# Two graph layers on one core: the order of work within a destination tile, and where its node projection stands

## The chip, the cores and the metric

The kernel runs on one core of a Trainium2 chip. The metric is the time of one execution on the device in microseconds (us); lower is better. Each kernel is timed in several runs, and one further execution is recorded by the hardware profiler. The engines are TensorE (PE; its weight loads are shown as PEld), VectorE (DVE), ScalarE (ACT), GpSimd (POOL) and SyncE (SP, which here only issues DMAs).

## The reference

The graph has N = 6250 nodes of D = 128 features and E = 200000 edges, sorted by destination, each of one of 200 types. Two layers follow each other, each with a residual and a layer norm:

```python
# layer 0: attention over the incoming edges of each node
hs = h[src]
a = hs @ Ws.T + h[dst] @ Wd.T + emb_rel[etype] @ Wr.T
e = leaky_relu((a @ attn_fc2_w.T)[:, 0], 0.01)
w = exp(e - segment_max(e, dst)[dst])
agg = segment_sum((w / segment_sum(w, dst)[dst])[:, None] * hs, dst)
agg = where(deg[:, None] > 0, agg, h)
x1 = layernorm(x + agg + h @ loop_weight)

# layer 1: two relational steps, the same edges, norm = deg ** -0.5
self_msg = where(in_deg == 0, h @ W_el, h @ W_sl)
msg = (rel_embed[etype] + h[src]) @ W_r
h = rrelu(segment_sum(msg, dst) * norm + self_msg)   # twice, other weights
out = layernorm(x1 + h)
```

## The kernel before, in words

The nodes are cut into NT = 50 tiles of TN = 125. A tile t's edges are a window of 128 x 33 edges of the sorted list. Because a tile's result x1 is complete once its own edges are done, the first relational step is begun within the same loop: for every tile the kernel also counts, for each pair of a source node and a destination node, the edges between them (a matrix AT of 50 blocks of 125 x 125, kept in HBM as `counts`) and multiplies these counts with the projected nodes. A second part behind the loop does the rest of the first step and the whole second step from the stored counts (L830).

Each engine has its own program, a loop over t in `act_fast`, `pe_fast`, `dve_fast`, `pool_fast` and `sp_fast`. An engine does its operations in the order in which they are written; between engines there are only semaphores. So the order of the calls in these five loops is the order of the work. For tile t from 1 on it is:

- GpSimd (L499 to L517) issues 33 gathers of 128 source rows each into one of two buffers `rows[:, t % 2]`. It may begin tile t when TensorE has finished the accumulation of tile t - 2 (semaphore `acc_c`).
- VectorE begins with `weights(t)` (L1007 to L1026): it waits for the gathers of the tile, adds the score terms (L1011), scans for each destination's maximum (L1013, L1014), has TensorE transpose the ends (L751, L752), scans over the row of 128 (L1017, L1018), sends the result through TensorE again (L756, L757) and forms z (L1022 to L1026). ScalarE then takes the exponential (L599) and scales 33 one-hot blocks with it (L605), and TensorE multiplies each with the gathered rows (L764): the attention sum of the tile.
- Meanwhile VectorE does `prepare_wide(t + 1)` (L963 to L978: the tables from which TensorE's `terms(t + 1)` makes the next tile's score terms) and the one-hot tables of two of the five counting batches, `batch(t, 0)` and `batch(t, 1)` (L1075 to L1087; the tables themselves are written by the helper `paired` at L983).
- TensorE, after the attention sum, does `terms(t + 1)`, then `row(t - 1)` (L725 to L733): t products of the counts of tile t - 1 with the projected nodes of all tiles so far, and two for the types. Then come batches 0 and 1 (L711), `types(t + 1)` (L687 to L695: 33 products each with the first 128 and the other 72 types, from the tables `hotb` and `toh`), the transpose `x1_in(t)` (L719), batch 2, the projection `x1_node(t)` of x1 by three weight matrices (L723), batches 3 and 4.
- VectorE, after its two batches, waits for `row(t - 1)` and adds it up in `row_sum(t - 1)` (L1067 to L1073), closes the attention sum and the variance in `finalize(t)` (L1028 to L1041), writes the next tile's node and type tables in `prepare_edges(t + 1)` (L987 to L1000; `hotb` and `toh`, also written at L983), finishes x1 in `normalise(t)` (L1043 to L1048), writes the tables of batches 2 and 3, takes the projection in `node_in(0, t)` (L1050 to L1059), writes the table of batch 4, and ends with `node_out(0, t)` (L1061 to L1065) and `terms(t + 1)` (L1002 to L1005).
- ScalarE copies what TensorE leaves in its accumulators: the terms, each batch (L533), the types (L548, L549), the transposed x1 (`node_t`, L572), two parts of the projection (`node_a`, L580 and L583) and the rest of the split of the projected nodes (`node_b`, L588). `roots(t)` (L567) takes the square roots that `normalise` needs. `node_in` waits for `node_a`, `node_b` for `node_in`, `node_out` for `node_b`; only then (`hs_ready`) may the next `row` run.
- SyncE issues the loads of the lists for tile t + 2, the broadcast lists, the terms' way through HBM, and the stores of x1 and of the counts, each behind its semaphore.

The wait that holds a tile for its gathers, the first of them on VectorE, is this:

```python
v.wait_ge(s("gath%d" % q), 16 * C * (t // 2 + 1))
v.tensor_tensor(u[:], rows[:, q, :, D], dr[:], ALU.add).then_inc(s("u_done"), 1)
```

Of the kernel before, what the change touches and what calls it, by code (L numbers as in the profile page):

```python
# [17 lines left out]
NT = N // TN  # L18
# [22 lines left out]
BT = TG // JB  # L41
# [84 lines left out]
def build(nc, x, src, dst, etype, emb_rel, loop_w, fc_w, fc2_w, rel_emb, W_r, W_sl, W_el, out):  # L126
    ctx = ExitStack()
    with ctx:
# [213 lines left out]
        def seq(*key):  # L342
            return SEQ[key]
# [191 lines left out]
        def act_fast(act):  # L535
# [59 lines left out]
            for t in range(NT):  # L595
                if t + 1 < NT:
                    self_in(t + 1)
                act.wait_ge(s("z_ready"), t + 1)
                act.activation(wexp[:, 0:C], z[:, 0:C], ACT.Exp).then_inc(s("w_ready"), 1)  # L599
                act.wait_ge(s("w_ready"), t + 1)  # L600
# [7 lines left out]
                if t == 0:  # L608
                    roots(0)
                    types(1)  # L610
                    for b in range(NGB):
                        n = seq("idx", b)
                        act_evac(act, n, idx[:, b * GB:(b + 1) * GB, :], bank[4 + n % NBK][:, :].rearrange("p (m g) -> p g m", g=GB))
                    for j in range(BT):
                        batch(0, j)
                    node_t(0)
                    node_a(0, 0)
                    node_b(0, 0)
                else:
                    for j in range(2):  # L620
                        batch(t, j)
                    roots(t)
                    if t + 1 < NT:
                        types(t + 1)
                    node_t(t)
                    batch(t, 2)
                    node_a(0, t)
                    batch(t, 3)
                    node_b(0, t)
                    batch(t, 4)  # L630
            node_t(NT)
            for t in range(NT):
                if t + 1 < NT:
# [21 lines left out]
        def pe_fast(pe):  # L655
# [90 lines left out]
            for t in range(NT):  # L746
# [36 lines left out]
                else:  # L783
# [2 lines left out]
                    if t + 1 < NT:  # L786
                        types(t + 1)
                    x1_in(t)
                    batch(t, 2)
                    x1_node(t)  # L790
                    for j in range(3, BT):
                        batch(t, j)
            row(NT - 1)

            pe.wait_ge(s("ev"), len(SEQ))
# [137 lines left out]
        def dve_fast(v, link):  # L933
# [73 lines left out]
            def weights(t):  # L1007
# [5 lines left out]
                link(v.tensor_tensor_scan(lf[:], Kx[:, 0:C], u[:], 0.0, ALU.add, ALU.max))  # L1013
                v.tensor_tensor_scan(lm_in[:, ::-1], Kx[:, C:0:-1], lf[:, ::-1], 0.0, ALU.add, ALU.max).then_inc(s("th_ready"), 1)  # L1014
                v.scalar_tensor_tensor(le[:], u[:], 0.01, u[:], ALU.mult, ALU.max)
                v.wait_ge(s("th_ps"), t + 1)
                v.tensor_tensor_scan(XY[0:1, 0, :], full[0:1, 0, :], bank[0][0:1, 0:P], 0.0, ALU.add, ALU.max)  # L1017
                link(v.tensor_tensor_scan(XY[0:1, 1, ::-1], full[0:1, 1, ::-1], bank[0][0:1, P:2 * P][:, ::-1], 0.0, ALU.add, ALU.max))  # L1018
                v.tensor_tensor(cfb[0:1, 0, 1:P], XY[0:1, 0, 0:P - 1], rowl[0:1, 0:P - 1], ALU.add)
                v.tensor_tensor(cfb[0:1, 1, 0:P - 1], XY[0:1, 1, 1:P], rowl[0:1, 0:P - 1], ALU.add).then_inc(s("cf_ready"), 1)  # L1020
                v.wait_ge(s("cf_ps"), t + 1)
                link(v.tensor_copy(cc[:], bank[0][:, 2 * P:2 * P + 2]))  # L1022
                link(v.scalar_tensor_tensor(M[:], FS[:], cc[:, 0:1], lm_in[:], ALU.add, ALU.max))
# [87 lines left out]
            for t in range(NT):  # L1111
                more = t + 1 < NT
# [3 lines left out]
                if t == 0:  # L1116
# [12 lines left out]
                    for j in range(BT):  # L1129
                        batch(0, j)  # L1130
                    normalise(0)
                    node_in(0, 0)
                else:
                    for j in range(2):
                        batch(t, j)
                    row_sum(t - 1)
                    finalize(t)
                    if more:
                        prepare_edges(t + 1)
                    normalise(t)  # L1140
                    for j in range(2, 4):
                        batch(t, j)
                    node_in(0, t)
                    batch(t, 4)
                node_out(0, t)
                if more:
                    terms(t + 1)
            row_sum(NT - 1)
            v.wait_ge(s("row_read"), NT)

# [596 lines left out]
```

## Time and profile before

| what | before |
|---|---|
| median of 3 runs | 3038.66 us (3036.94 to 3043.57) |
| the profiled execution | 3049.69 us |
| its span from first to last instruction | 3047.8 us |
| mean granted clock of TensorE | 0.866 of full speed |
| first score operation of tile 0, of tile 49 (L1011) | 103.36 us, 2290.41 us |
| end of the last `row` in the tile loop (L733) | about 2340.5 us |
| busy: PE, DVE, POOL, ACT | 76%, 65%, 52%, 41% of the span |

All times within the execution count from the first instruction. The loop over the tiles runs from about 100 to 2340 us, the part behind it to the end. A busy share is an average over both parts, and the second one is TensorE's almost alone; what sets a tile's length has to be read from the waits and from single tiles. In a row of the timeline the first two numbers are start and duration, then engine, line, operation, what is written from what, the count of merged instructions, and in brackets the idle time of the engine ahead of it with what ended it.

### The profile page before, as it was taken

How to read it: one execution, taken by the hardware profiler on the slowest of the kernel's cores; microseconds unless marked ns; L12 is line 12 of the kernel's file. 1: busy time of each engine (PE TensorE's matmuls, PEld its weight loads, DVE VectorE, ACT ScalarE, POOL GpSimd, SP SyncE). 2: the span in 40 equal slices, each digit the busy share in tenths (PEclk: the TensorE clock that was granted, in tenths of full speed). 3: DMA queues.
4: the chain of work that ended last, by engine and by line, in shares of the span. 5: the costliest groups of instructions: out<-in, count | busy, mean ns of one | idle time of the engine just before them, and what ended most of it. 6: DMA issues, size and time to landing. Idle time of an engine off the chain costs nothing.

```text
span 3047.8 us, 48173 instructions
## 1 busy us (share of the span) xinstructions
PE 2305.9 (76%) x17758; PEld 1889.7 (62%) x17758; DVE 1996.2 (65%) x4272; ACT 1246.6 (41%) x3413; POOL 1588.2 (52%) x1674
## 2 busy tenths in 40 slices
PE   1567667767677767767776777767778999999998
PEld 0456555556555656655665666656666886777776
DVE  7788888887777778777777776677763236222232
ACT  1355555555545545554554554545543123000000
POOL 3777777777777776676667666666640000000000
PEclk6688888888788878888888888878889999999999
DMA  6555554554545444444444444444423554555554
GB/s 186 157 160 142 157 163 140 163 162 144 152 140 162 134 153 143 148 142 134 155 130 139 153 128 134 144 129 137 127 85 126 172 183 128 187 189 203 197 191 168
DMA packets 182336, 463.72 MB, mean 152 GB/s; under 512 B 86080, under 2 KB 114040, under 8 KB 162273
## 3 DMA queue, kind: packets, MB, share of 16 engines
q1 hardware_dynamic: 126746, 345.50, 33.3%
q0 software_dynamic: 53600, 114.24, 15.6%
q8 instruction: 143, 2.34, 0.3%
q10 hardware_dynamic: 1752, 0.86, 0.1%
q14 instruction: 95, 0.78, 0.1%
HBM read 362.61 MB, written 97.84 MB: 151 GB/s over the span
## 4 chain that ended last, share of the span: by engine, by line
PE 52%; DVE 22%; POOL 10%; issue 6%; ACT 5%; DMA 5%; SPq 1%; ACTq 0%; DVEq 0%; POOLq 0%
PE bank L830 14%; PE bank L764 13%; DVE arena L983 10%; POOL arena L515 10%; PE bank L731 7%; PE bank L692 5%; DMA arena<-counts 4%; PE bank L694 3%; PE bank L711 3%; ACT arena L533 2%; PE bank L723 1%; PE bank L810 1%; ACT arena L605 1%; PE bank L682 1%; DMA wlp<-n_L_gnn_loop_weight_dram 1%
## 5 line engine op out<-in xcount | busy, mean ns | idle before, releaser
L515 POOL DMA_INDIRECT arena<-rows,srcw x1650 | 1568.5, 951 | 641.6 <-issue 494.2
L533 ACT ACTIVATE arena<-bank 128x500 bf16<-128x500 f32 (+3 forms) x960 | 471.8, 536 | 463.9 <-PE bank L711 355.1
L830 PE MATMUL bank<-arena 125*125 125x384 bf16 x3725 | 627.1, 327 | 23.6 <-DMA arena<-counts 22.1
L830 PEld LDWEIGHTS bank<-arena 125*125 125x125 bf16 x3725 | 507.4, 137 | 146.2 <-issue 30.8
L764 PE MATMUL bank<-arena 128*125 128x130 f32 x3300 | 502.9, 325 | 89.2 <-ACT arena L605 89.2
L764 PEld LDWEIGHTS bank<-arena 128*125 128x125 f32 x3300 | 493.2, 229 | 93.5 <-ACT arena L605 93.4
L983 DVE TENSOR_TENSOR arena<-bank,idx 128x2500 bf16<-128x2500 bf16 x500 | 537.6, 1134 | 3.0 <-PE bank L711 1.2
L711 PE MATMUL bank<-arena 128*128 128x250 bf16 x2500 | 378.5, 286 | 175.7 <-DVE arena L983 94.7
L605 ACT ACTIVATE arena<-arena,wexp 128x128 f32<-128x128 bf16 x1650 | 487.4, 386 | 1.7
L711 PEld LDWEIGHTS bank<-arena 128*128 128x128 bf16 x2500 | 225.3, 102 | 321.0 <-ACT arena L533 140.1
L692 PE MATMUL bank<-arena 128*128 128x125 bf16 x1650 | 179.8, 308 | 296.4 <-DVE arena L983 296.4
L692 PEld LDWEIGHTS bank<-arena 128*128 128x128 bf16 x1650 | 167.8, 147 | 310.4 <-DVE arena L983 310.4
L960 DVE TENSOR_TENSOR arena<-arena,bank 128x4224 bf16<-128x4224 int16 x150 | 344.1, 2350 | 1.7
L1154 DVE SCALAR_TENSOR_TENSOR arena<-bank,norm,arena 125x128 f32<-125x128 f32 x99 | 34.6, 350 | 423.6 <-PE bank L833 302.6
L731 PE MATMUL bank<-arena 125*125 125x384 bf16 x1275 | 217.9, 328 | 0.5 <-ACT arena L533 0.5
L548 ACT ACTIVATE arena<-bank 128x125 bf16<-128x125 f32 x50 | 13.9, 278 | 492.7 <-PE bank L694 483.5
L731 PEld LDWEIGHTS bank<-arena 125*125 125x125 bf16 x1275 | 170.0, 136 | 42.7 <-issue 11.3
L639 ACT ACTIVATE rstd<-mv,epst 125x1 f32<-125x1 f32 x50 | 14.7, 294 | 437.7 <-DVEq L1193 437.7
L983 DVE TENSOR_TENSOR arena<-bank,et 128x6600 bf16<-128x6600 bf16 x50 | 179.2, 3583 | 0.0
L1055 DVE SCALAR_TENSOR_TENSOR arena<-bank,iso,slt 125x128 f32<-125x128 f32 x100 | 34.8, 348 | 183.5 <-ACT slt L583 183.3
L1071 DVE SCALAR_TENSOR_TENSOR arena<-bank,norm,arena 125x128 f32<-125x128 f32 x50 | 17.5, 350 | 193.5 <-PE bank L733 193.5
L694 PE MATMUL bank<-arena 128*72 128x125 bf16 x1650 | 123.4, 244 | 0.0
(232 smaller groups left out, 2172.6 us busy)
## 6 DMA issues: line engine op xcount, KB each, us to landing
arena<-counts SPq DMA_DIRECT2D x124, 812.5 KB, 5.6
counts<-arena SPq DMA_DIRECT2D x50, 1562.5 KB
arena<-dst SPq DMA_DIRECT2D x50, 1056.0 KB
arena<-etype SPq DMA_DIRECT2D x50, 1056.0 KB
arena<-rows,srcw POOLq DMA_INDIRECT x1650
edge_terms<-arena SPq DMA_DIRECT2D x200, 12.4 KB
xt<-in_x_dram SPq DMA_DIRECT2D x50, 62.5 KB
dense_input<-arena SPq DMA_DIRECT2D x50, 62.5 KB
```

What stands on the lines that cost most here:

```text
L515: pool.indirect_dma_start(out=rows[:, q, c, :], out_offset=None, in_=rows0, in_offset=bass.IndirectOffsetOnAxis(ap=srcw[:, q, c:c + 1], ax ...
L533: act.activation(o, i, ACT.Copy).then_inc(s("ev"), 1)
L605: act.activation(hot[:, n % RING, :], hotb[:, c, :], ACT.Copy, scale=wexp[:, c:c + 1]).then_inc(s("wm"), 1)
L692: pe.matmul(bank[3][:, 0:TN], toh[:, c, 0:P], hotb[:, c, 0:TN], start=(c == 0), stop=(c == C - 1))
L694: r = pe.matmul(bank[3][0:R2, TN:2 * TN], toh[:, c, P:R], hotb[:, c, 0:TN], start=(c == 0), stop=(c == C - 1))
L711: r = pe.matmul(b_[:, (gi - 2 * i) * CW:(gi - 2 * i + 1) * CW], ohl[:, sl, gi * GC + c, :], ohm[:, sl, gi * GC + c, :], start=(c == 0), st ...
L731: pe.matmul(o, AT[0:TN, h, :], hs0[0:TN, h, :], start=(h == 0), stop=False)
L764: r = pe.matmul(bank[2][0:TN, 0:D + 2], hot[:, n % RING, 0:TN], rows[:, q, c, 0:D + 2], start=(c == 0), stop=(c == C - 1))
L830: r = pe.matmul(o, ring[0:TN, m % RD, h - h0, :], hs[k][0:TN, h, :], start=(h == first), stop=(h == last - 1))
L960: return v.tensor_tensor(out_.rearrange("p (j t) -> p j t", t=2), list_.rearrange("p (j t) -> p j t", t=2), two[:, None, :].broadcast_to(s ...
L983: return v.tensor_tensor(hot_.rearrange("p c (j t) -> p c j t", t=2), iotap[:, 0:w].rearrange("p (j t) -> p j t", t=2)[:, None, :, :].broa ...
L1055: v.scalar_tensor_tensor(acc[0:TN, t, :], b_[0:TN, 0:D], iso[0:TN, t:t + 1], slt[0:TN, n % 2, :], ALU.mult, ALU.add)\
```

## The change

Three things are reordered; no operation is added or taken away, and no buffer changes.

- VectorE: `prepare_edges(t + 1)` now stands ahead of `row_sum(t - 1)` and `finalize(t)`; the table of batch 2 is written ahead of `normalise(t)`, those of batches 3 and 4 behind it.
- TensorE: batches 2, 3 and 4 follow each other, and the projection `x1_node(t)` comes behind them at the end of the tile. ScalarE's `node_a` follows likewise.
- The steps behind the projection go into the next tile: `node_in(0, t - 1)` into `weights(t)` ahead of the wait for the transposed ends, `node_out(0, t - 1)` into `weights(t)` ahead of the wait for the second pass through TensorE, and ScalarE's `node_b(0, t - 1)` ahead of the exponential. The last tile's are written behind the loop.

```diff
@@ act_fast
             for t in range(NT):
                 if t + 1 < NT:
                     self_in(t + 1)
+                if t >= 1:
+                    node_b(0, t - 1)
                 act.wait_ge(s("z_ready"), t + 1)
...
                     node_a(0, 0)
-                    node_b(0, 0)
...
                     node_t(t)
-                    batch(t, 2)
+                    for j in range(2, BT):
+                        batch(t, j)
                     node_a(0, t)
-                    batch(t, 3)
-                    node_b(0, t)
-                    batch(t, 4)
+            node_b(0, NT - 1)
             node_t(NT)
@@ pe_fast
                     x1_in(t)
-                    batch(t, 2)
+                    for j in range(2, BT):
+                        batch(t, j)
                     x1_node(t)
-                    for j in range(3, BT):
-                        batch(t, j)
@@ dve_fast, weights
                 v.scalar_tensor_tensor(le[:], u[:], 0.01, u[:], ALU.mult, ALU.max)
+                if t >= 1:
+                    node_in(0, t - 1)
                 v.wait_ge(s("th_ps"), t + 1)
...
                 v.tensor_tensor(cfb[0:1, 1, 0:P - 1], XY[0:1, 1, 1:P], rowl[0:1, 0:P - 1], ALU.add).then_inc(s("cf_ready"), 1)
+                if t >= 1:
+                    node_out(0, t - 1)
                 v.wait_ge(s("cf_ps"), t + 1)
@@ dve_fast, loop
                     normalise(0)
-                    node_in(0, 0)
                 else:
                     for j in range(2):
                         batch(t, j)
+                    if more:
+                        prepare_edges(t + 1)
                     row_sum(t - 1)
                     finalize(t)
-                    if more:
-                        prepare_edges(t + 1)
+                    batch(t, 2)
                     normalise(t)
-                    for j in range(2, 4):
+                    for j in range(3, BT):
                         batch(t, j)
-                    node_in(0, t)
-                    batch(t, 4)
-                node_out(0, t)
                 if more:
                     terms(t + 1)
+            node_in(0, NT - 1)
+            node_out(0, NT - 1)
             row_sum(NT - 1)
```

## Rows read from the trace of the kernel before

**Rows 1.** The page's first part: busy time and share of each engine.
```profile
PE 2305.9 (76%) x17758; PEld 1889.7 (62%) x17758; DVE 1996.2 (65%) x4272; ACT 1246.6 (41%) x3413; POOL 1588.2 (52%) x1674
```

**Rows 2.** Waits of the whole run: engine, line, awaited; us in total, times, longest.
```profile
PE bank L692 <- DVE arena L983: 296.4, 50, 6.5
...
DVE arena L1071 <- PE bank L733: 193.5, 47, 14.3
DVE arena L1055 <- ACT slt L583: 183.3, 54, 4.4
...
POOL arena L515 <- PE bank L764: 124.4, 28, 8.0
```

**Rows 3.** GpSimd's gathers grouped by line, 115 to 1064.7 us, then 1109 to 2254 us.
```profile
L515 POOL DMA_INDIRECT arena<-rows,srcw x759 | 718.4, 946 | 231.4 <-issue 230.4 <-PE bank L764 0.9
...
L515 POOL DMA_INDIRECT arena<-rows,srcw x825 | 780.6, 946 | 367.4 <-issue 243.9 <-PE bank L764 123.5
```

**Rows 4.** Timeline of tile 45, first scan to types: start, duration, engine, line.
```profile
2101.92 0.41 DVE L1017 TENSOR_TENSOR_SCAN XY<-full,bank 1x128 f32<-1x128 f32 x1 [2.11 <-PE bank L752]
...
2105.34 9.75 ACT L605 ACTIVATE arena<-arena,wexp 128x128 f32<-128x128 bf16 x33
...
2114.53 4.29 DVE L983 TENSOR_TENSOR arena<-bank,idx 128x2500 bf16<-128x2500 bf16 x4
...
2118.24 7.53 PE L731 MATMUL bank<-arena 125*125 125x384 bf16 x45
...
2126.13 0.35 DVE L1071 SCALAR_TENSOR_TENSOR arena<-bank,norm,arena 125x128 f32<-125x128 f32 x1 [7.31 <-PE bank L733]
...
2129.13 0.27 DVE L990 TENSOR_SCALAR dl<-dstw,thr 128x66 bf16<-128x66 int32 x1
2129.25 0.39 PE L711 MATMUL bank<-arena 128*128 128x250 bf16 x2 [0.30 <-ACT arena L533]
...
2131.93 3.58 DVE L983 TENSOR_TENSOR arena<-bank,et 128x6600 bf16<-128x6600 bf16 x1
...
2135.57 3.65 PE L692 MATMUL bank<-arena 128*128 128x125 bf16 x33 [5.93 <-DVE arena L983]
...
2136.47 4.28 DVE L983 TENSOR_TENSOR arena<-bank,idx 128x2500 bf16<-128x2500 bf16 x4
...
2139.01 2.11 PE L694 MATMUL bank<-arena 128*72 128x125 bf16 x33
```

**Rows 5.** Timeline of the end of tile 45 and the first scan of tile 46.
```profile
2142.62 0.81 PE L723 MATMUL bank<-wall,nT 128*125 128x384 f32 x2
...
2144.11 0.35 DVE L1055 SCALAR_TENSOR_TENSOR arena<-bank,iso,slt 125x128 f32<-125x128 f32 x1 [3.35 <-ACT slt L583]
2144.38 0.28 DVE L1059 TENSOR_TENSOR tmp<-bank,arena 125x128 f32<-125x128 f32 x1
...
2146.81 1.04 PE L711 MATMUL bank<-arena 128*128 128x250 bf16 x8 [1.83 <-DVE arena L983]
...
2148.15 0.39 PE L711 MATMUL bank<-arena 128*128 128x250 bf16 x2 [0.30 <-ACT arena L533]
...
2149.21 0.41 DVE L1017 TENSOR_TENSOR_SCAN XY<-full,bank 1x128 f32<-1x128 f32 x1 [1.03 <-PE bank L752]
```

**Rows 6.** Timeline of GpSimd: first gather of tile 1, last gather of tile 8.
```profile
115.06 0.94 POOL L515 DMA_INDIRECT arena<-rows,srcw  x1 [0.30 <-issue]
...
444.32 0.94 POOL L515 DMA_INDIRECT arena<-rows,srcw  x1 [0.30 <-issue]
```

**Rows 7.** Timeline of VectorE: first score operation of tile 8 and of tile 49.
```profile
448.23 0.21 DVE L1011 TENSOR_TENSOR u<-arena,dr 128x33 f32<-128x33 f32 x1 [1.18 <-DMA arena<-rows,srcw]
...
2290.41 0.21 DVE L1011 TENSOR_TENSOR u<-arena,dr 128x33 f32<-128x33 f32 x1
```

**Rows 8.** Busy time by stretch: length, PE, PEld, DVE, ACT, POOL, clock, DMA share, GB/s.
```profile
200.00:738.00 538.00, 375.42 (x3333) 310.76 (x3333) 441.93 (x875) 302.98 (x819) 406.97 (x430) 0.85 0.52 154
...
1670.00:2290.00 620.00, 459.90 (x3777) 379.69 (x3776) 444.13 (x877) 304.86 (x824) 387.03 (x409) 0.84 0.43 128
```

## Prediction, made before the changed kernel was run

> **What bounds the kernel now.** I read the page's busy shares first, then the waits of the whole run, then the work of the tile loop by stretches, then single tiles on the timeline. The busy shares [rows 1] name no bound: TensorE stands highest at 76%, GpSimd at 52%. The waits say where the loop loses time [rows 2]. TensorE waits 50 times, 5.9 us on average, before L692, the types of the next tile, for the one-hot tables that VectorE writes at L983. VectorE itself waits 47 times, 193.5 us together, before L1071 for the end of the row's accumulation (L733), and 54 times, 183.3 us, before L1055 for ScalarE's L583. These are three links of one ring. Row's accumulation on TensorE, row_sum and finalize on VectorE, then prepare_edges on VectorE, then types on TensorE: while one works the other stands.
>
> The fourth wait is the one that decides the size of the result. GpSimd waits only 28 times for TensorE (L764), 124.4 us in the whole run [rows 2]. Everything else in its time is issue work: from 115 to 1064.7 us it sent 759 gathers of 33 per tile, busy 718.4 us with 231.4 us between them, so (718.4 + 231.4) / 759 = 1.2514 us each and 41.30 us for a tile's 33 [rows 3]. Over the later stretch the busy time of one is the same, 946 ns, and the space between two is 243.9 us over some 800 of the 825, 0.30 us; only there come the waits for buffers, 123.5 us of the 124.4 [rows 3]. So GpSimd has no idle time until tile 24 and 123.5 us after it. A tile cannot start its scores before its 33 gathers have landed (the wait at L1010), so **41.30 us per tile is a floor** that the order of the other engines cannot move.
>
> **The ring of a late tile before.** Tile 45, from its first scan (L1017, 2101.92) to that of tile 46 (2149.21), takes 47.29 us [rows 4, 5]. In it VectorE has finished the tables of batches 0 and 1 at 2114.53 + 4.29 = 2118.82 and then waits 7.31 us; the row's 45 products begin at 2118.24, and with the two relation products row_sum can start at 2126.13. Row_sum and finalize end at 2129.13, 3.0 us later, prepare_edges' last table at 2131.93 + 3.58 = 2135.51, and types, which TensorE could have begun at 2129.25 + 0.39 = 2129.64, begin at 2135.57 [rows 4]: 5.93 us lost. One row product costs (2126.0 - 2118.24) / 47 = 0.165 us, so the same ring is about 0.165 us shorter for each tile further ahead.
>
> **The change, part by part.**
>
> *prepare_edges ahead of row_sum.* Nothing is added or taken away. Its operations last from 2129.13 to 2135.51 for the tables, 6.38 us, and 0.45 us more for the three short ones behind (taken from 2136.47 less 2135.51, of which the rest is normalise) [rows 4]. They would start at 2118.82 and the tables be ready at 2125.20, VectorE free at 2125.65. Their own waits are met by then: ScalarE's 33 scalings, begun at 2105.34, last 9.75 us and end at 2115.1, and the types of tile 45 itself were counted in the tile before. TensorE's row and batches 0 and 1 end at 2129.64 as before, and types start there, 5.93 us earlier. The row ends at 2126.09, so row_sum starts as before at 2126.13 and finalize ends at 2129.13: in tile 45 the moved work fits into the wait of 7.31 us. In a tile whose row ends sooner than the tables it does not, and row_sum comes later than before; VectorE is then late by 6.83 us less the old wait, which is made up because prepare_edges no longer stands behind it. So for early tiles the ring is set by VectorE: tables at 23.3 us after the scan.
>
> *Batch 2 ahead of normalise, batches 3 and 4 on TensorE in one run.* One table pair costs 4.29 / 2 = 2.15 us. Batch 2: 2129.13 to 2131.3. Normalise, by the 0.96 us between 2135.51 and 2136.47 less the 0.45 us, is 0.5 us: 2131.8. Batch 3: to 2133.95. Types last from 2135.57 to 2141.12, 5.55 us [rows 4], so in the new order from 2129.64 to 2135.2. The transpose of x1 has its input by then; batch 2 follows and, at 1.73 us for a batch (2146.81 to 2148.15 + 0.39, [rows 5]), ends at 2137.1 with the transpose. Batch 3 runs to 2138.9. The table of batch 4 waits for the buffer of batch 2: 2137.1 to 2139.3. Batch 4 on TensorE: 2139.35 to 2141.1.
>
> *Projection x1_node at the tile's end, node_in, node_b and node_out in the next tile's head.* The projection takes 0.81 us [rows 5], now behind batch 4: 2141.9. Before, it lay between batches 2 and 3 while batch 4's table was not there (the wait of 1.83 us before 2146.81), so it was covered; now it is on the path. Behind it ScalarE's two copies and the first step of node_in (L1055) start 2144.11 - 2143.43 = 0.68 us after the projection's end; L1055 and L1059 together take 0.55 us (2144.11 to 2144.38 + 0.28). The next scan thus starts at 2141.9 + 0.68 + 0.55 = 2143.1 or 2143.2. Without them it would have started 2149.21 - 2148.54 = 0.67 us after TensorE's last work, at 2142.6. So 0.55 us of the chain is visible where TensorE is the last; where a tile waits for its gathers, projection and copies are long done and L1055 and L1059 lie in the wait of 1.03 us before the scan [rows 5]. Of the rest: node_b, one copy of the size that L1059 handles in 0.28 us, is queued ahead of ScalarE's exponential; the first scaling started 3.4 us after the scan (2101.92 to 2105.34), in which ScalarE waited for VectorE's scores, so it fits. Node_out, of the same size, stands before VectorE's wait for TensorE's two small products. If either cover went, 0.28 us a tile. Queued behind the waiting node_in are the scans, behind them z and all of the tile's scalings; that is why I keep the 0.55 us in. Queues of SP and GpSimd: no DMA is moved. The stores of x1 and of counts and the load of the next terms are issued behind the same events, which all come earlier.
>
> *Sum for tile 45:* 2143.2 - 2101.92 = 41.3 us in place of 47.29. A gain of 6.0 us, and just the gather's 41.30. For tile t below it, 0.165 us less each, until at about tile 18 the tables (23.3 us after the scan) and no longer the row come last: 41.3 - 27 x 0.165 = 36.8, with some waiting for x1 37 to 38 us. Hence in **tiles 1 to 45 the gathers come last**, and in 46 to 48 the ring is longer by 0.17, 0.33 and 0.5 us, 1.0 together.
>
> *From tile to kernel.* The first gather of tile 1 is issued at 115.06 and does not depend on the edit [rows 6]. Tile 49's last is number 49 x 33 = 1617 from there: 115.06 + 1616 x 1.2514 = 2137.3. From the issue of a tile's last gather to the first score operation where VectorE waited for it: 444.32 to 448.23, 3.9 us [rows 6, 7]. Tile 49 then starts at 2141.2 where it started at 2290.41 [rows 7]: **149.2 us earlier**. The 1.0 us of the last three tiles comes off. The last tile has no next tables to prepare and now has its node steps in the open before the last row, about 0.81 + 0.68 + 0.55 and two steps of 0.28 = 2.6 us, against batches that no longer wait as long for VectorE; I take 0 and keep 3 us on either side. The second layer from about 2340 us on is TensorE's and untouched. Sum: -148 us. The profiled execution, 3049.69 us with its 1.9 us around the span, would become 2901; the median of the runs shown is 11.03 us lower, 3038.66, and would become **2890.5**.
>
> **What the price of a gather could be.** The sum hangs on 1.2514 us in late tiles packed more tightly. The row for it is the early stretch, in which GpSimd was never held up for a buffer and VectorE was busy for 441.93 of 538 us, at a DMA share of 0.52; in the late one it was 444.13 of 620 us and 0.43 [rows 8]. The new late tile will be like the early tile, and the early tile's gathers cost no more than the late one's [rows 3].
>
> The Trainium skill, "SBUF — State Buffer", section "SBUF: two separate sides", speaks against this change: VectorE in a two-port mode locks GpSimd out of a shared port pair for a whole instruction, so that GpSimd cannot write the descriptors of its DMAs. By that rule VectorE working where it stood idle would hold up gathers, and the time could come out longer than before; the trace disagrees so far, with 946 ns in both stretches, and the rule is the third rival's companion.
>
> **Rivals.**
>
> *The ring is longer than worked out.* The types, the batches and the projection may run at 1.2 GHz, the lower of TensorE's two levels; the mean granted clock in the loop is 0.85 and 0.84 [rows 8], so something does. Two more microseconds in each tile would put the crossing with 41.30 near tile 33 and cost 0.165 x (1 + 2 + ... + 15) = 19.8 us where the forecast has 1.0: 2909; three microseconds, crossing near 27, 0.165 x 231 = 38.1 us: 2928. For it: a ring of many handovers never closes as tightly as on paper. Against it: early tiles have 3 to 4 us to spare, so that only late ones pay.
>
> *Only the ring counts.* Someone who reads the waits alone would take 6.0 us off 48 tiles: 3038.7 - 288 = 2751. It needs gathers faster than the trace has in any stretch. For it speaks only that GpSimd is busy 52% of the span; against it the floor of [rows 3].
>
> *Slower than before: gathers stretched by VectorE.* If the moved tables, 5.9 us of the 6.38 us in a tile, held up GpSimd for their length, 49 tiles would take 47.2 us: 115.06 + 49 x 47.2 = 2428 for the last gather, 290 us later than in the forecast, 3180. It decides from 1.344 us a gather on: (2290.4 - 3.9 - 115.06) / 1616. Against it, the same tables lie under gathers today and none is late.
>
> *No effect.* The tables could be held by another wait at their new place, so that types start as before. Against it: the scalings end at 2115.1, before the tables' new start. It would give 3039.
>
> **How the numbers follow.** Forecast 0.75 (2875 to 2905, which takes in the last tile's 3 us, 0 to 7 us for the late rings and a tenth of a per cent or two in the gather's distance without the profiler); longer ring 0.17 (2905 to 2935); only the ring 0.02; no effect 0.02; slower 0.04. The range that should hold 8 in 10 is 2875 to 2925. Two runs of this kernel can be told apart from some 0.2% on, 6 us: faster 0.94, same 0.02, slower 0.04.
>
> **What the new profile would show.** Right, if L692 no longer waits for VectorE by 6 us; if GpSimd's waits for L764 shrink from 123.5 us to nearly nothing; if L1011 waits for gathers in most tiles; if the starts of tiles lie 41.3 us apart to the end. Wrong, if gathers lie further apart than 1.25 us (third rival), if GpSimd still waits tens of microseconds for L764 (longer ring), or if L1055 waits in the head of each tile.

## The result and the profile after the change

The changed kernel takes **2894.46 us** (median, 2889.17 to 2901.14) where the kernel before took 3041.64 us on the same chip: ratio 0.9516, 95% interval 0.9502 to 0.9529, 147.2 us less. The forecast was 2890.5 us, 148 us less. The profiled execution lasted 2892.03 us with a span of 2890.1 us; the one before had 3047.8 us.

Lines of changed functions have moved a little: L1010 is the first score operation (L1011 before), L1018 the first scan (L1017), L982 the tables (L983), L1058, L1062 and L1067 the steps of the node (L1055, L1059, L1064), L1074 the first line of row_sum (L1071).

The page of the changed kernel, busy shares, the chain that ended last by engine and by line, and the group of the types:

```profile
PE 2245.4 (78%) x17758; PEld 1823.7 (63%) x17758; DVE 1989.4 (69%) x4272; ACT 1267.7 (44%) x3413; POOL 1587.6 (55%) x1674
...
POOL 54%; PE 18%; issue 18%; DMA 4%; DVE 4%; SPq 1%; ACT 0%; ACTq 0%; POOLq 0%; DVEq 0%
...
L692 PE MATMUL bank<-arena 128*128 128x125 bf16 x1650 | 119.1, 241 | 43.9 <-DVE arena L982 43.8
```

GpSimd is busy for the same time as before, but the chain now runs through it: 54%, with 18% of issue between its gathers, where before the chain gave TensorE 52%, VectorE 22% and GpSimd 10%. TensorE's wait ahead of the types fell from 296.4 us [rows 2] to 43.9 us.

Waits of the changed kernel, whole run (engine, line, awaited: us in total, times, longest):

```profile
POOL arena L515 <- issue: 502.6, 1649, 0.3
...
DVE u L1010 <- DMA arena<-rows,srcw: 257.8, 48, 9.3
```

GpSimd's 124.4 us for L764 [rows 2] are gone; all but one of its 1650 gathers follow the last at 0.3 us. VectorE now waits for gathers in 48 tiles. The gathers grouped by line, 115 to 1064.7 us, then 1064.7 to 2139 us:

```profile
L515 POOL DMA_INDIRECT arena<-rows,srcw x760 | 718.5, 945 | 231.7 <-issue 231.7
...
L515 POOL DMA_INDIRECT arena<-rows,srcw x857 | 811.1, 946 | 261.2 <-issue 261.2
```

That is (718.5 + 231.7) / 760 = 1.2503 us and (811.1 + 261.2) / 857 = 1.2512 us from one gather to the next; [rows 3] gave 1.2514. The gain is in the tile loop. The first score operation of tile 49, on the timeline:

```profile
2142.29 0.21 DVE L1010 TENSOR_TENSOR u<-arena,dr 128x33 f32<-128x33 f32 x1 [8.98 <-DMA arena<-rows,srcw]
```

It stood at 2290.41 [rows 7]: 148.1 us earlier. The last tile, from there to the end of its row, fell from 50.1 to 48.5 us. The part behind the loop was 8 us shorter in this execution. I take that for no effect of the edit: the profiled execution before lies 8.05 us above its median and the one after 2.43 us below, the medians are 147.2 us apart, and from the start of tile 49 to the end the runs below take 747 to 774 us, with either order of the work.

### The profile page after: what moved, and what is told of

Its sections match the earlier page's. It is cut to its first block, busy times and chain, and to the rows that moved or that the text cites. A ratio compares the mean times of both kernels' runs of the same rounds, so it can differ in the third digit from the quotient of the medians.

```text
span 2890.1 us, 48125 instructions
## 1 busy us (share of the span) xinstructions
PE 2245.4 (78%) x17758; PEld 1823.7 (63%) x17758; DVE 1989.4 (69%) x4272; ACT 1267.7 (44%) x3413; POOL 1587.6 (55%) x1674
## 4 chain that ended last, share of the span: by engine, by line
POOL 54%; PE 18%; issue 18%; DMA 4%; DVE 4%; SPq 1%; ACT 0%; ACTq 0%; POOLq 0%; DVEq 0%
POOL arena L515 53%; PE bank L829 15%; DMA arena<-counts 4%; PE bank L809 1%; DMA wlp<-n_L_gnn_loop_weight_dram 1%; PE bank L731 1%; DVE arena L1157 0%; DVE arena L1158 0%; DVE arena L1156 0%; PE bank L832 0%; PE bank L764 0%; POOL arena L508 0%; DVE arena L1180 0%; DMA arena<-rows,srcw 0%; DVE arena L902 0%
## 5 line engine op out<-in xcount | busy, mean ns | idle before, releaser
L764 PE MATMUL bank<-arena 128*125 128x130 f32 x3300 | 501.3, 326 | 86.6 <-ACT arena L607 86.6
L764 PEld LDWEIGHTS bank<-arena 128*125 128x125 f32 x3300 | 491.6, 233 | 90.8 <-ACT arena L607 90.8
L982 DVE TENSOR_TENSOR arena<-bank,idx 128x2500 bf16<-128x2500 bf16 x500 | 540.9, 1135 | 10.7 <-PE bank L711 8.2
L711 PE MATMUL bank<-arena 128*128 128x250 bf16 x2500 | 369.1, 280 | 116.9 <-ACT arena L533 94.2
L711 PEld LDWEIGHTS bank<-arena 128*128 128x128 bf16 x2500 | 218.2, 100 | 254.8 <-ACT arena L533 143.9
L1156 DVE SCALAR_TENSOR_TENSOR arena<-bank,norm,arena 125x128 f32<-125x128 f32 x99 | 34.6, 350 | 415.6 <-PE bank L832 294.5
L1010 DVE TENSOR_TENSOR u<-arena,dr 128x33 f32<-128x33 f32 x50 | 10.6, 212 | 258.0 <-DMA arena<-rows,srcw 257.8
L751 PE MATMUL bank<-ident,lf 128*1 128x128 f32 x100 | 24.1, 333 | 200.6 <-DVE lm_in L1013 200.6
L982 DVE TENSOR_TENSOR arena<-bank,et 128x6600 bf16<-128x6600 bf16 x50 | 179.2, 3584 | 0.0
L692 PE MATMUL bank<-arena 128*128 128x125 bf16 x1650 | 119.1, 241 | 43.9 <-DVE arena L982 43.8
L692 PEld LDWEIGHTS bank<-arena 128*128 128x128 bf16 x1650 | 112.1, 110 | 51.0 <-DVE arena L982 50.5
L588 ACT ACTIVATE arena<-tmp 125x128 bf16<-125x128 f32 x100 | 30.9, 309 | 227.7 <-DVE tmp L1062 227.7
```

What stands on the lines that cost most here:

```text
L588: act.activation(hs[k][0:TN, t, D:2 * D], tmp[0:TN, n % 2, :], ACT.Copy).then_inc(s("h1"), 1)
L692: pe.matmul(bank[3][:, 0:TN], toh[:, c, 0:P], hotb[:, c, 0:TN], start=(c == 0), stop=(c == C - 1))
L711: r = pe.matmul(b_[:, (gi - 2 * i) * CW:(gi - 2 * i + 1) * CW], ohl[:, sl, gi * GC + c, :], ohm[:, sl, gi * GC + c, :], start=(c == 0), st ...
L764: r = pe.matmul(bank[2][0:TN, 0:D + 2], hot[:, n % RING, 0:TN], rows[:, q, c, 0:D + 2], start=(c == 0), stop=(c == C - 1))
L982: return v.tensor_tensor(hot_.rearrange("p c (j t) -> p c j t", t=2), iotap[:, 0:w].rearrange("p (j t) -> p j t", t=2)[:, None, :, :].broa ...
L1156: link(v.scalar_tensor_tensor(o, b_[0:TN, 0:D], n_, acc[0:TN, t, :], ALU.mult, ALU.add))
```

## The experiments

Each ratio is to the kernel before on the same chip.

### Which part brings the gain

e1 has prepare_edges ahead of row_sum and nothing else; e2 has the rest of the change, with prepare_edges where it was. The table of batch 2 stands behind normalise in both, as before, so that its move belongs to neither part.

```diff
@@ e1_tables: dve_fast of the kernel before
                     for j in range(2):
                         batch(t, j)
+                    if more:
+                        prepare_edges(t + 1)
                     row_sum(t - 1)
                     finalize(t)
-                    if more:
-                        prepare_edges(t + 1)
@@ e2_projection: dve_fast of the changed kernel
-                    if more:
-                        prepare_edges(t + 1)
                     row_sum(t - 1)
                     finalize(t)
-                    batch(t, 2)
+                    if more:
+                        prepare_edges(t + 1)
                     normalise(t)
-                    for j in range(3, BT):
+                    for j in range(2, BT):
                         batch(t, j)
```

> The kernel before with one part of the change alone: prepare_edges ahead of row_sum and finalize; projection and node steps stay where they were. Theory (gathers on GpSimd are the floor, 41.3 us a tile): this part already brings the tile's own chain under the floor. In a late tile types start 5.9 us earlier and only the wait of batch 4's table behind node_in stays, some 0.5 us; so tiles start 41.3 us apart and the time is that of the whole change within 5 us, 2890 to 2900 us. Rival (the parts add up, because the chain and not the gathers sets the tile): 0.5 us more in each of 48 tiles, 2918 us or above.

Measured: 2894.03 us, ratio 0.9504 (0.9485 to 0.9524). One move of VectorE's work brings all of it; the interval overlaps that of the whole change.

> The other part alone: projection at the tile's end, its node steps in the next tile's head, prepare_edges at its old place behind finalize. Theory: the ring row, row_sum, prepare_edges, types stays closed; a late tile gains what batch 4's table no longer waits for node_in less the projection now in the open, about 0.4 us of 47.3, early tiles are held by their gathers: 3020 to 3041 us, GpSimd still waits over 90 us for TensorE at L764. Rival (the two parts share the gain): some 2965 us.

Measured: 2992.16 us, ratio 0.9831 (0.9804 to 0.9857), 53 us less than before. This missed: the second part alone is worth more than the forecast 3020 to 3041 us. Waits of e2:

```profile
POOL arena L515 <- issue: 496.9, 1630, 0.3
...
PE bank L692 <- DVE arena L982: 295.5, 50, 6.5
...
POOL arena L515 <- PE bank L764: 68.3, 19, 6.0
...
DVE arena L1058 <- ACT slt L583: 81.1, 46, 5.0
```

TensorE still waits for the types' tables, but VectorE's wait for ScalarE's L583 went from 183.3 us [rows 2] to 81.1 us. TensorE's batches (L711) also waited for their tables, before the change and then in e2:

```profile
PE bank L711 <- DVE arena L983: 94.7, 51, 3.4
```

```profile
PE bank L711 <- DVE arena L982: 22.9, 50, 3.4
```

So the waits say that the order before held VectorE for the projection ahead of batch 4's table, and TensorE's last batch with it; I had looked at what the projection costs at its new place, not at what it held up at the old one. Together the parts give no more than the first alone, and the next group shows why.

### Does GpSimd set the pace afterwards?

The floor was argued from 33 gathers of 1.2514 us a tile. e3 halves the bytes of a gather and keeps their number; the others lower the number, of the changed kernel (e6, e9), of the kernel before (e5) and of each part (e7, e8).

```diff
@@ e3_half_bytes
                 for c in range(C):
+                    w = HW if t < 2 else HW // 2
...
-                        out=rows[:, q, c, :], out_offset=None, in_=rows0,
+                        out=rows[:, q, c, 0:w], out_offset=None,
+                        in_=rows0 if t < 2 else rows0.rearrange("n (a f) -> (n a) f", a=2),
@@ e5 to e8: FEW = 27; e9: FEW = 31
-                for c in range(C):
+                for c in range(C if t < 2 else FEW):
...
-                v.wait_ge(s("gath%d" % q), 16 * C * (t // 2 + 1))
+                v.wait_ge(s("gath%d" % q), 16 * (C + FEW * (t // 2)))
```

> The changed kernel, but from tile 2 on each gather fetches 264 bytes a row in place of 528, the number of gathers unchanged; half of each row's features then stay those of tiles 0 and 1, so the attention sums differ from the reference. Theory (the number of gathers that GpSimd issues is the floor): still 1.25 us a gather, tiles 41.3 us apart, 2885 to 2897 us. Rival (the bytes of the DMA engines are the floor, 1.1 MB less of some 5.9 MB a tile): tiles some 34 us apart and then held by the chain of 38 us, about 2730 us.

Measured: 2897.89 us, ratio 0.951 (0.9489 to 0.953); gathers of e3 by line, 200 to 2000 us:

```profile
L516 POOL DMA_INDIRECT arena<-rows,srcw x1436 | 1363.4, 949 | 437.9 <-issue 437.9
```

Half the bytes, and still 949 ns (946 with all of them) and 0.305 us between two: the price is per gather.

> The kernel before, with only 27 of the 33 gathers of each tile from tile 2 on (the last six columns keep the rows of tiles 0 and 1, so the attention sums differ from the reference). GpSimd then needs 27 x 1.2514 = 33.8 us a tile. Theory (before, the tile's own chain sets the length): only tiles 1 to 15 get a little shorter, 41.3 to some 40.5 us; 3025 to 3040 us. Rival (gathers set it before, too): 7.5 us a tile in at least the first 15, 2930 us or below.

Measured: 3054.13 us beside 3054.7, ratio 0.9993 (0.9976 to 1.0011). A miss, and a useful one: the kernel before was hardly held by its gathers, early tiles included. In the profile of e5 tile 49 starts at 2286.33, only 4.1 us earlier. GpSimd's waits in e5, then in e6:

```profile
POOL arena L516 <- PE bank L765: 478.9, 45, 15.6
```

> The changed kernel with 27 gathers a tile from tile 2 on (same part left out). Theory (the changed order's own chain is 37.5 to 38.7 us and lies hidden under 41.3 us of gathers): 3.4 us less in each of 48 tiles, about 165 us, 2720 to 2745 us, and GpSimd waits for TensorE at L764 again. Rival (the chain of the changed order is what the prediction worked out, 37 us in early tiles to 41.3 us in tile 45): about 2790 us. Rival (something else than the gathers holds the tile at 41.3 us): 2890 us.

Measured: 2730.01 us, ratio 0.893 (0.8888 to 0.8971), as expected.

```profile
POOL arena L516 <- PE bank L765: 169.1, 43, 5.7
```

With 27 gathers GpSimd waits for buffers (for L765, the accumulation) in nearly every tile of either kernel, so the other engines set the pace: 40 to 48.5 us a tile before, 37.0 to 37.5 us in most tiles after and 39.5 us at most. The same six gathers fewer bring nothing that can be measured before the change; after it they take the ratio from 0.9516 to 0.893, 179 us of 3050.

> prepare_edges moved alone, 27 gathers a tile from tile 2 on (same part left out). With the gathers out of the way the chain of this part alone shows. Theory (the second part is worth something that the gathers hide): 1 to 2 us a tile longer than the whole change with 27 gathers, 50 to 100 us above it. Rival (the first part is all there is): the same time within 10 us.

Measured: 2814.6 us, ratio 0.9202 (0.9167 to 0.9236), within the expectation: 85 us above e6. Without the gathers' floor the second part, with the table of batch 2 ahead of normalise, does bring something on top of the first.

> Projection moved alone, 27 gathers a tile from tile 2 on (same part left out). With 33 gathers this part alone took about 50 us off and its early tiles lay at 41 us. Theory: those early tiles were held by gathers too and become some 2 us shorter: 2955 to 2975 us. Rival (its chain is 41 us there): 2985 us or above.

Measured: 3001.09 us, ratio 0.9809 (0.9769 to 0.9848). Missed by 26 us; the rival held. Free of the floor, the tables are worth 240 us, the projection's move 54 us and the whole change 325 us. In the kernel with 33 gathers 147 us of the 325 are seen.

> The changed kernel with 31 of 33 gathers a tile from tile 2 on (the last two columns keep the rows of tiles 0 and 1, so the attention sums differ from the reference). Theory (each gather that GpSimd issues costs the tile 1.2514 us until the chain of some 38 us is reached): 2 x 1.2514 x 48 = 120 us less than the changed kernel, about 0.9115 of the kernel before. Rival (DMA traffic: two gathers are 0.14 MB of 5.9 MB a tile): about 1 us a tile, 45 us less, 0.936.

Measured: 2774.47 us beside 3039.97, ratio 0.9127 (0.9108 to 0.9146). Against the changed kernel's 0.9516 this is 0.0389 of 3040, 118 us, for two gathers fewer in 48 tiles; 2 x 48 x 1.2514 = 120. Each gather in a tile now costs its full price.

### Why the types run faster

The ring of tile 46 after the change is 38.69 us, not some 41.4. Timeline of the changed kernel, VectorE and TensorE, from the scan of tile 46 (a tile whose gathers were there in time):

```profile
2019.82 0.41 DVE L1018 TENSOR_TENSOR_SCAN XY<-full,bank 1x128 f32<-1x128 f32 x1 [0.56 <-PE bank L752]
...
2039.82 3.58 DVE L982 TENSOR_TENSOR arena<-bank,et 128x6600 bf16<-128x6600 bf16 x1
...
2043.95 0.35 DVE L1074 SCALAR_TENSOR_TENSOR arena<-bank,norm,arena 125x128 f32<-125x128 f32 x1 [0.15 <-DVE LS L999]
```

```profile
2035.84 7.69 PE L731 MATMUL bank<-arena 125*125 125x384 bf16 x46
...
2047.24 1.98 PE L692 MATMUL bank<-arena 128*128 128x125 bf16 x33
2049.06 1.98 PE L694 MATMUL bank<-arena 128*72 128x125 bf16 x33
...
2050.99 1.03 PE L711 MATMUL bank<-arena 128*128 128x250 bf16 x8
...
2056.56 0.81 PE L723 MATMUL bank<-wall,nT 128*125 128x384 f32 x2
```

The next scan starts at 2058.51. The tables are ready at 2043.40 and row_sum starts 0.55 us later, at 2043.95; TensorE takes the types 3.84 us after the tables are there, without a wait. They last from 2047.24 to 2050.99, 3.75 us, where they took 5.55 us [rows 4].

Windows of the kernel before around the types of tile 45: row, idle time, types, and what follows (length, PE, PEld, DVE, ACT, POOL, granted clock, DMA share, GB/s); then row and types of tile 46 of the changed kernel:

```profile
2118.30:2126.00 7.70, 7.70 (x49) 6.43 (x49) 0.52 (x1) 0.47 (x2) 5.79 (x7) 1.00 0.75 264
2129.70:2135.50 5.80, 0.00 (x0) 0.00 (x0) 5.80 (x3) 1.93 (x4) 4.58 (x5) 0.74 0.31 67
2135.50:2141.10 5.60, 5.53 (x68) 5.52 (x69) 5.18 (x11) 0.00 (x0) 4.08 (x6) 0.66 0.27 60
2141.10:2148.60 7.50, 4.78 (x36) 2.95 (x34) 3.93 (x11) 5.43 (x15) 5.67 (x7) 1.00 0.25 56
```

```profile
2035.90:2043.60 7.70, 7.70 (x49) 6.48 (x49) 7.67 (x10) 0.47 (x2) 5.87 (x7) 1.00 0.73 260
...
2047.20:2051.00 3.80, 3.80 (x70) 3.78 (x69) 3.45 (x6) 2.19 (x4) 2.88 (x4) 1.00 0.35 73
```

In the kernel before, TensorE does nothing for 5.8 us, the granted clock leaves 1.00 (2.4 GHz) in that time, and the types run at a mean of 0.66, so mostly at the lower level, 0.5 (1.2 GHz). All runs agree: where L692 waits 295 us and more (before, e2, e5, e8) one of its products lasts 308 or 309 ns; where it waits 43 to 46 us, 236 to 241 ns; and in e11, below, whose added operations bring half of the wait back (148.3 us), 277 ns. e12 tests the cause in the kernel before, by giving TensorE other work in the idle time:

```diff
@@ e12_filled_idle: pe_fast of the kernel before
             def types(t):
+                if t >= 2:
+                    for _ in range(90):
+                        pe.matmul(bank[3][:, 2 * P:2 * P + TN], relW[:, 0, 0, 0:P], relW[:, 0, 0, 0:TN], start=True, stop=True)
                 pe.wait_ge(s("hot_ready"), t + 1)
```

> The kernel before with 90 products of 128x125 bf16 on constants (into columns of a PSUM bank that nothing reads) ahead of types from tile 2 on, in the 5.9 us in which TensorE waits for VectorE's tables; the order of the work is that of before. Theory: the idle time ahead of types is what lowers the granted clock (0.74 in the idle stretch and 0.66 in the types of tile 45 of before, 1.00 after the change), so that types last 5.55 us instead of 3.75 us. Then L692's mean falls from 308 ns to about 241, the granted clock in types is near 1.00, and where the ring of engines sets the pace, some 34 tiles from tile 16 on, each tile is 1.8 us shorter: 61 us, a ratio of 0.977 to 0.985 to before; early tiles stay at the gathers' 41.3 us. Rival 1: types are slow by what they read (tables written just before), not by the idle time: L692 stays near 308 ns and the time within 0.3% of before. Rival 2: a low clock is only moved to other products of the tile: L692 falls, but L731 or L764 rise above their 328 and 326 ns and the time stays within 0.3%.

Measured: 2972.41 us beside 3049.51, ratio 0.9752 (0.9728 to 0.9775), 77 us less. Lines of e12, the filling products and the two kinds of types:

```profile
L691 PE MATMUL bank<-relW 128*128 128x125 bf16 x4320 | 245.4, 218 | 0.0
...
L696 PE MATMUL bank<-arena 128*128 128x125 bf16 x1650 | 102.8, 223 | 58.8 <-DVE arena L987 58.8
L698 PE MATMUL bank<-arena 128*72 128x125 bf16 x1650 | 100.0, 220 | 0.0
```

4320 products whose result nobody reads make the kernel faster. The types fall from 308 and 244 ns to 223 and 220 ns, and the granted clock in those of tile 46 (2108.7 to 2112.4 us) is 1.00; the row's products stay at 328 ns and the accumulation's at 324 (325 before), so no low clock was pushed elsewhere. A late tile lasts 45.07 us from scan to scan, against 47.29 [rows 4, 5]. The gain lies a little outside the expected ratio, on the good side. The theory stands: **the wait cost not only its own 5.9 us but also about 2 us of slow types behind it**, and the change takes away both.

### Uneven tiles

The starts of tiles after the change lie mostly in turn some 37 to 39 and 44 to 45 us apart. Timelines of the changed kernel: GpSimd's last gather of tiles 45 and 46, SyncE's stores of the counts (1.5 MB), VectorE's first score operation:

```profile
1970.24 0.94 POOL L515 DMA_INDIRECT arena<-rows,srcw  x1 [0.30 <-issue]
...
2011.46 0.94 POOL L515 DMA_INDIRECT arena<-rows,srcw  x1 [0.30 <-issue]
```

```profile
1973.50 0.34 SPq L415 DMA_DIRECT2D counts<-arena  x1
...
2011.58 0.34 SPq L415 DMA_DIRECT2D counts<-arena  x1
```

```profile
2017.98 0.21 DVE L1010 TENSOR_TENSOR u<-arena,dr 128x33 f32<-128x33 f32 x1 [8.38 <-DMA arena<-rows,srcw]
```

Tile 45 starts at 1972.89, 1.71 us after its last gather's end (1971.18), and the store goes out behind it. In tile 46 the store goes out while the last gather is being issued, and the tile starts 5.58 us after its end (2012.40). A tile that starts late sends its store late, behind the next tile's gathers, and so on in turn. e4 sends the store after the next tile's first score operation:

```diff
@@ e4_late_store: SyncE's loop
+                if t >= 1:
+                    sp.wait_ge(s("u_done"), t + 1)
+                    store_counts(t - 1)
...
                 store_x1(t)
-                store_counts(t)
+            store_counts(NT - 1)
```

> The changed kernel, but SyncE issues the store of a tile's counts only after the next tile's score sum has read the last gather (behind that tile's list loads). In the changed kernel tiles start 37 and 45 us apart by turns. Theory: the last gathers of each second tile land some 4 us late because the 1.5 MB store of the counts goes out just before them; with the store behind them every tile starts 41.3 us after the last. The sum over two tiles does not change, as GpSimd's issue sets it; only the last tile's landing may be 4 us earlier: 2888 to 2895 us. Rival (the turns cost time): 2 to 3 us a tile, 2780 us.

Measured: 2894.98 us, ratio 0.9508 (0.949 to 0.9526). Tiles 45 and 46 start 1.75 and 1.70 us after their last gather's end, the starts from tile 1 on lie 40.6 to 41.9 us apart, and the time is the same. In the changed kernel, too, all 23 tiles that start over 4 us after their last gather's end are tiles in which a store went out shortly ahead of that end, by 2.2 us at most. So the store causes the alternation, and it costs nothing, since GpSimd doesn't wait for a landing before the next tile's gathers.

### Gathers beside VectorE

In tile 0, seven gathers took longer; GpSimd and VectorE of the changed kernel:

```profile
82.45 2.58 POOL L515 DMA_INDIRECT arena<-rows,srcw  x1 [0.30 <-issue]
85.34 2.58 POOL L515 DMA_INDIRECT arena<-rows,srcw  x1 [0.30 <-issue]
```

```profile
82.06 1.83 DVE L1099 SCALAR_TENSOR_TENSOR arena<-arena 125x1600 f32<-125x1600 f32 x1
83.92 0.99 DVE L1100 TENSOR_SCALAR arena<-arena 125x1600 f32<-125x1600 f32 x1
84.95 1.82 DVE L1101 TENSOR_TENSOR arena<-arena 125x1600 f32<-125x1600 f32 x1
```

They lie beside the long operations of the edge records. e10 moves these records to an earlier place; e11 adds operations of one input in SBUF to 34 tiles, ahead of the moved tables.

```diff
@@ e10_early_records: dve_fast
+            v.wait_ge(s("xs_copied"), NXP)
+            records()
             for k in range(2):
                 v.wait_ge(s("relW_ps"), k + 1)
...
             prepare_edges(0)
-            records()
             terms(0)
@@ e11_locking_ops: prepare_edges, scr in columns of SBUF
+                if 2 <= t <= 35:
+                    for _ in range(3):
+                        link(v.tensor_scalar(scr[:, 1, :], scr[:, 0, :], 2.0, None, ALU.mult))
+                        link(v.tensor_scalar(scr[:, 0, :], scr[:, 1, :], 0.5, None, ALU.mult))
```

> The changed kernel with VectorE's edge records (ten operations on 125 x 1600 elements, 14.1 us, once per execution) moved from beside the gathers of tile 0 to the start of the second part, when GpSimd still waits for its first list; their scratch is put elsewhere. In the profile of the changed kernel seven gathers beside them take 1.36 to 2.58 us in place of 0.94. Theory (they hold GpSimd up, and GpSimd's queue is the path from there to tile 49): gathers start at 52 us, so those still beside the last 7 us of the records stay slow; 3 to 6 us less, 2888 to 2892 us. Rival (slow gathers of tile 0 come from the DMA queues being filled): no difference within 2 us.

Measured: 2896.96 us, ratio 0.9533 (0.9516 to 0.9549); no gain, so a miss in time. Timeline of GpSimd in e10, a gather beside the records at their new place, and the first gather from the records:

```profile
57.55 2.26 POOL L516 DMA_INDIRECT arena<-rows,srcw  x1 [0.31 <-issue]
...
102.41 0.95 POOL L509 DMA_INDIRECT arena<-edge_records,gidx  x1 [3.89 <-issue]
```

The slow gathers moved with the records, five of them now (1.43 to 2.26 us, at 53 to 62 us), and those at their old place take 0.94 to 0.96 us. So VectorE's records cause them. The time won went into the 3.89 us ahead of L509 (1.14 us in the changed kernel); what GpSimd waited for there is open. Tile 1's first gather came at 114.99, not at 113.97, which is within the 112.8 to 116.2 us of all runs.

> The changed kernel with work added where VectorE has time: six operations on 128 x 640 float elements, SBUF to SBUF with one input, some 0.45 us each, ahead of prepare_edges in 34 of the 50 tiles. VectorE waits for gathers 2 to 9 us in these tiles, so its own chain has room for 2.7 us. Theory (such operations hold GpSimd's gathers up as the edge records do, by about half their length): 1.3 us in each of 34 tiles, some 45 us, 2940 us, and the mean gather in these tiles is longer than 0.946 us. Rival (work in a wait costs nothing): 2892 to 2898 us.

Measured: 2893.59 us, ratio 0.9511 (0.9491 to 0.9531). The theory missed, the rival held. Lines of e11, 190 to 1500 us:

```profile
L515 POOL DMA_INDIRECT arena<-rows,srcw x1047 | 992.2, 948 | 319.3 <-issue 319.3
...
L994 DVE TENSOR_SCALAR arena<-arena 128x640 f32<-128x640 f32 x94 | 53.7, 571 | 2.1
L995 DVE TENSOR_SCALAR arena<-arena 128x640 f32<-128x640 f32 x94 | 51.1, 544 | 3.2
```

The gathers take 948 ns (946 in the same stretch of the changed kernel); of the 131 beside an added operation, five took over 1.0 us, the longest 1.12 us. The added operations vary from 0.48 to 0.72 us, and 73 of the 78 that last over 0.52 us end 1.26 to 1.27 us after the start of the gather that they began beside: here it is the operation that is stretched.

Short operations can make a gather slow as well. The five slowest gathers of the changed kernel behind tile 0 took 1.12 to 1.23 us, and each ended 0.82 to 0.83 us after the end of node_out's L1067, an fp32 operation of 0.27 us with two inputs in SBUF at its new place. Three of the seven in tile 0 ended 0.81 to 0.82 us after a record of two inputs, the other four 0.12 us after one of one input. What decides whether the gather or the operation gives way, no run here isolates.

## Why the prediction came out, step by step

- **Floor of 41.30 us a tile: held.** Gathers came 1.2503 and 1.2512 us apart; e3 and e9 confirm that it is their number that counts, and e6 that nothing else holds the tiles there. That the kernel before ran many early tiles at 41.1 to 42 us was no sign of this floor, as e5 shows: its chain of engines was about as long.
- **Types freed by the earlier tables: held.** They start 27.4 us after the tile's scan in tile 46; the working gave 27.7 for tile 45. TensorE's remaining waits for the tables, 43.8 us in all, lie in the first 20 tiles and shrink from 6.5 us in tile 0 and 3.5 us in tile 1 to 0.4 us in tile 19; the working had the tables come last up to about tile 18.
- **The step that failed: "41.3 us in place of 47.29" for tile 45, and with it the 1.0 us for tiles 46 to 48.** The working moved the types with their duration of 5.55 us, measured behind the idle time that the change removes. They last 3.75 us. All behind them comes earlier, and the ring of tile 46 is 38.69 us where the steps give 41.4. Of these 2.7 us the types are 1.8; the types' start (0.5 us), the batches behind them (0.3 us) and the end of the tile (0.1 us) are the rest. The end of the tile was sized well: 1.14 us from the projection's end (2057.37) to the scan, against 1.23. The miss cost the forecast only that 1.0 us, since the floor covers the ring; with fewer gathers it would have cost 2.7 us in a late tile. The ring of early tiles was put at 37 to 38 us and is 37.0 to 37.3 in e6, but for one tile of 35.7.
- **The rival of a longer ring fell, its sign reversed.** It feared the lower clock for the new order; the lower clock belonged to the old.
- **Start of tile 49: 2141.2 forecast, 2142.29 measured, by errors that cancel in part; so close a hit is luck.** The first gather of tile 1 came at 113.97, not 115.06 (-1.1); 1616 gaps took 2021.2 us, not 2022.3 (-1.1); from the issue of the last gather (2135.15) to the start it took 7.1 us, not 3.9 (+3.2). The 3.9 us came from one tile; in e4, without a store nearby, it is 2.7 us.
- **Last tile, 0 with 3 us on either side: held**, at -1.6 us.
- **The projection's move: its worth was not asked.** The working charged 0.55 us for it and looked for no gain at the old place. Alone it is worth 53 us (e2), on top of the tables, and with batch 2's table moved, 85 us without the floor (e7, e6), and nothing in the kernel as it is (e1).
- **"Starts of tiles 41.3 us apart": true of the mean alone**, (2142.29 - 157.02) / 48 = 41.36 us from tile 1 to tile 49; single tiles take 37.1 to 45.8.
- **Slower by stretched gathers: fell.** The moved tables, with one operand in PSUM, hold up none: the 776 gathers beside L982 behind tile 0 took 944 ns on average and 1.06 us at most. That the trace disagreed "in both stretches" left out tile 0, where seven gathers took 1.40 to 2.58 us in the kernel before as well. The Trainium skill, "SBUF — State Buffer", section "SBUF: two separate sides", has VectorE in a two-port mode and GpSimd lock each other out of the shared ports, whichever starts first keeping them for its whole instruction. The trace agrees in that one of the two waits: beside the records of tile 0 the gathers (up to 2.58 us), beside the added operations of e11, fp32 from SBUF to SBUF like the copies that the section takes as its example, mostly the operations (up to 0.72 us). That the start decides is not shown here: the gather of 78.73 us, 1.36 us long, began 0.24 us ahead of the record beside it. e11's own theory, gathers held for half an operation's length, would have made about 2940 us; it took 2893.59.

## What to carry to other kernels

Work out the floor of every engine that feeds the loop before pricing a shorter chain: here 325 us were to be had from the chain, and one engine's 33 instructions of 1.25 us let 147 us through. A duration measured right behind a stall belongs to the stall: look at the granted clock in that stretch, and move the work with the duration that it has when TensorE comes to it busy. When such a stall can't be taken away, filler products in it may be worth a try; here they gave 77 us.

## What the runs showed of the hardware

- The granted clock fell in 5.8 us without TensorE work (0.74 in that stretch), and the types behind ran at 0.66; idle time filled, 308 ns a product became 223 ns (e12).
- A gather of 128 rows costs GpSimd 0.95 us and 0.30 us of issue, with 264 bytes a row as with 528 (e3).
- The last gather of tile 45 had landed 1.7 us after the end of its issue, that of tile 46, with a store of 1.5 MB sent beside it, 5.6 us after; with the store sent later it was 1.6 to 2.5 us from tile 1 on (e4).
- A gather beside fp32 operations of 1600 elements a partition took up to 2.58 us (changed kernel, e10); beside those of 640 the longest took 1.12 us, and it was mostly the operations that were stretched, from 0.48 to 0.72 us at most (e11).
